# Attention beside a mixture of experts: projections and outputs' tail one column later, the gather split around the attention's addition

## The chip, the cores and the metric

One core of one Trainium2 chip. The metric is the device time of one execution in microseconds (us), the median of the runs. Engines carry their names in the profile: PE is TensorE (PEld its weight loads), DVE is VectorE, ACT is ScalarE, POOL is GpSimd, SP is the engine that only issues transfers.

## The reference, cut to what matters

```python
xn = layernorm(x)                     # x: (32, 256, 128), 8192 tokens of 128
# attention, 16 heads of 8
q, k, v = silu(xn @ Wq.T), silu(xn @ Wk.T), silu(xn @ Wv.T)
f = log_sigmoid(xn @ Wf.T);  k = k / max(norm(k), 1e-12)
S = exp(f) * S + outer(k, v)          # a scan over the 256 tokens of a sequence
o = q . S                             # per head
o = o * sigmoid(xn @ Wg1.T @ Wg2.T)
a = (o - mean(o)) / sqrt(var(o) + 1e-5) * ln_w @ Wo.T
# feed-forward, 8 experts, hidden 512, the best 2 of each token
w = softmax of the two largest of (xn @ Wg + bg)
m = sum over both of w_e * ((xn @ W0_e + b0_e) * silu(xn @ W1_e + b1_e) @ W2_e + b2_e)
out = x + a + m
```

## The kernel before, in words

**Front part.** The first 160 us normalise all tokens, route them, and sort the 16384 pairs of token and expert into blocks of 512 slots of one expert each (at most 39; this input fills 36). The normalised rows with the experts' weights go to memory (`xn_dram`), and the input is copied to `out` there.

**Main loop.** Every engine has its own program, and its order is written out by hand. `step(u, ...)` (one for each engine, run by `pairs_in_steps`, then once for u = 16) handles the attention of unit u, 512 tokens, and the blocks b = 2u and 2u + 1 of the experts. A step has eight columns v = 0 to 7. In column v VectorE takes part v of the recurrence: the scan (L1078), `hide` of the previous column's hidden chunk (L1049: bias added, times the gate), the product of keys and values for the next part (L1069), and the product of queries and state (L1087). Column v is also chunk c = v % 4 of block 2u + v // 4: TensorE's `up` makes the gate's product into bank 0 and then the other one, three matmuls each; ScalarE's `gate` (L725) reads bank 0, and only then may TensorE write the next gate's product there. In columns 1 and 5 TensorE first does `down` of the block before (L1330, L1332), and after `up` turns the next block's rows (`turn_slots`).

**Bank 7, handed round.** The projections of unit u + 1 (values V, decays F, queries Q, gates G), the turned outputs of unit u - 1 (`turn_outputs`) and their product with Wo (`output_product`) all use one bank of PSUM, `misc_ps`, in the order V, F, Q, turned, G, WO. `misc_done` counts what TensorE put there, `misc_read` what was taken out. In the step before the change TensorE does V, F, Q in columns 1 to 3, turned in 4, G in 5, WO in 7; ScalarE takes V, F, Q, G in the same columns (`values`, `decays`, `queries`, `gates`); `values` also stores its rows to memory (L750).

**The outputs' tail.** VectorE's `gate_o` (column 2) multiplies the collected output by its gate, `statistics_o` and `means_o` (column 5) take its mean and variance, ScalarE's `std_of_o` (column 6, L773) the square root and then loads SiLU's table again (`load_silu_table`, L695), VectorE's `inverse_std_o` (column 7, L1117) the reciprocal. ScalarE's `scale_outputs` (L782) scales the product with Wo, at the head of column 0 of the next step, into `attn`.

**GpSimd** issues all indirect transfers: `gather(b, q)` brings block b's rows into `slot_rows` (four transfers of 128 rows, L566), `scatter(b, q)` adds the finished rows of block b to `out` in memory (four, L578), `add_attention` adds a unit's `attn` to `out` (one transfer, L586). Additions to `out` may not be under way together, so `add_attention` waits for the landing of all scatters so far (`y_out`), `attention_added` waits for its landing (`attn_out`) before the next scatter, and a scatter waits for the landing of the one before it. The step's order is: addition for unit u - 2, gather of block 2u + 2, wait for the addition, scatter of 2u - 1, gather of 2u + 3, scatter of 2u. A gather waits for the tokens' list (`slot_tokens`, L743, columns 0 and 4), a scatter for `scale_rows` (L734 and L737, columns 2 and 6).

**SP** issues the loads, in this order in a step: keys of unit u + 1 (L458, L461), weights of block 2u + 1 (`load_up`, L439, 1 MB) and its second matrix and biases (L443 to L445), then a wait for the store of the values (`v_out`), four loads of values (L466, 256 KB each), weights of block 2u + 2 and the rest of that block, four more loads of values.

After step 16 come a last pair of blocks in a loop of its own, and then the addition for unit 15 and the last scatter.

Of the kernel before, what the change touches and what calls it, by code (L numbers as in the profile page):

```python
# [40 lines left out]
UNITS = T // UNIT  # L41
# [5 lines left out]
SUBS = BLOCK // P  # L47
# [19 lines left out]
def build(nc, x, w_proj, wg1, wg2t, wot, ln_w, gate_b, w0, w1, w2, biases, b2,  # L67
# [11 lines left out]
    with ExitStack() as ctx:  # L79
# [442 lines left out]
        def _(pool):  # L522
# [36 lines left out]
            def gather(b, q):  # L559

                wait(pool, xs_turned, b - 1)
                wait(pool, weight_ready, b - 1)
                pool.wait_ge(tokens_in_ready, b + 1)  # L563
                stand_apart(pool)
                for s in range(SUBS):
                    pool.indirect_dma_start(slot_rows[:, q, s], None, xn_dram,  # L566
                                            bass.IndirectOffsetOnAxis(tokens_in[:, q, s:s + 1], 0)
                                            ).then_inc(rows_in[q], 16)

# [24 lines left out]
            def step(u, par, k, first, full, more):  # L594
                b = 2 * u
                if exists(u - 2):
                    add_attention(u - 2, par, b - 1)
                gather(b + 2, 0)
                if exists(u - 2):
                    attention_added(u - 2)  # L600
                if not first:
                    scatter(b - 1, 1)
                gather(b + 3, 1)
                scatter(b, 0)
# [16 lines left out]
        def _(act):  # L621
# [164 lines left out]
            def step(u, par, k, first, full, more):  # L786
                for v in range(HD):
                    q, c = v // HC, v % HC
                    b = 2 * u + q
                    if v == 0 and exists(u - 2):  # L790
                        scale_outputs(u - 2, par)
                    if c == 2:
                        slot_high_part(b + 1, 1 - q)
                    gate(b, q, c, u)
                    if c == 0:
                        slot_tokens(b + 2, q)
                    if c == 2 and not (first and q == 0):
                        scale_rows(b - 1, 1 - q)
                    if c == 3:
                        slot_weights(b + 1, 1 - q, u + q)  # L800
                    if more:
                        if v == 1:
                            values(u + 1, 1 - par)
                        if v == 2:
                            decays(u + 1, 1 - par)
                        if v == 3:
                            queries(u + 1, 1 - par)
                        if v == 5:
                            gates(u + 1, 1 - par)
                    if v == 6 and not first:  # L810
                        std_of_o(u - 1)
# [32 lines left out]
        def _(dve):  # L844
# [286 lines left out]
            def step(u, par, k, first, full, more):  # L1131
                for v in range(HD):
# [17 lines left out]
                    if not first:  # L1150
                        if v == 2:
                            gate_o(u - 1, 1 - par)
                        if v == 5:
                            statistics_o(u - 1)
                            means_o(u - 1)
                        if v == 7:
                            inverse_std_o(u - 1)
# [9 lines left out]
            step(UNITS, 0, UNITS // 2, False, False, False)  # L1167
            pairs = all_pairs(dve)
# [10 lines left out]
        def _(pe):  # L1179
# [200 lines left out]
            def step(u, par, k, first, full, more):  # L1380
                for v in range(HD):
                    q, c = v // HC, v % HC
                    block_part(u, q, c, first and q == 0)
                    if more:
                        if 1 <= v < 4:
                            project(u + 1, (V, F, Q)[v - 1], (MISC_V, MISC_F, MISC_Q)[v - 1])
                        if v == 5:
                            project(u + 1, G, MISC_G)
                    else:
                        if v == 3:  # L1390
                            skip_misc(misc_at(u + 1, MISC_V), 3)
                        if v == 5:
                            skip_misc(misc_at(u + 1, MISC_G), 1)
                    if not first:
                        if v == 1:
                            collect_four(u - 1, 1 - par, 1)
                        if v == 4:
# [3 lines left out]
                    else:  # L1401
                        if v == 4:
# [85 lines left out]
```

## Time and profile before

| | us |
|---|---|
| median of 3 runs | 745.73 (745.46 to 746.1) |
| profiled execution | 752.79 |
| its span | 751.1 |
| mean granted clock of TensorE over the span | 0.938 |

The profile is of one execution. The span is the time from its first instruction to its last; the profiled execution's own time has a little around it. In a group's row stand the line, the engine, the operation, what is written and read, the count, then the busy time and the mean duration, then the idle time of the engine just before those instructions, with what ended most of it. `issue` there means that the engine waited for nothing that the profile shows. Transfers are issued on GpSimd in 1.1 to 1.6 us each and land later; GpSimd's durations are the issue, not the transfer.

### The profile page before, as it was taken

To read this page: it belongs to the slowest core of one execution; us is meant where nothing else is said; L and a number is where in the kernel's file an instruction comes from. 1 tells how busy PE (TensorE), PEld (TensorE's weight loads), DVE (VectorE), ACT (ScalarE), POOL (GpSimd) and SP (SyncE) were. 2 spreads that over 40 slices of the span, in tenths; PEclk is the share of its full clock that TensorE was granted. 3 is DMA by queue.
4 is the path that set the end of the run, shared out by engine and by line. 5 is a ranking of instruction groups with operands and counts; after the bars stand their busy time and mean duration, and the time that the engine had idled before them with its cause. 6 is when DMAs were issued, how large, how long until landed. Compare 5 with 4: busy or idle time off the path is not lost. (4 is left out here: it accounts for less than half of the span.)

```text
span 751.1 us, 12908 instructions
## 1 busy us (share of the span) xinstructions
PE 605.1 (81%) x3364; PEld 449.4 (60%) x3364; DVE 605.7 (81%) x1094; ACT 352.0 (47%) x794; POOL 451.6 (60%) x344
## 2 busy tenths in 40 slices
PE   0579667664998898987989889798988988989950
PEld 0456222343776677765777667676767766776840
DVE  6997899858798999898898999888999899954210
ACT  1225558842245544464443654435554365345420
POOL 0751000041476878768786686876768678787774
PEclk9999889957999999999999999999999999999995
DMA  9898374177889989889697998979989899656633
GB/s 259 303 317 288 118 219 131 50 208 233 248 202 198 242 202 254 209 199 262 153 270 173 237 251 186 260 162 226 235 195 262 189 226 242 166 108 134 168 58 31
DMA packets 102909, 151.55 MB, mean 202 GB/s; under 512 B 16738, under 2 KB 62932, under 8 KB 96980
## 3 DMA queue, kind: packets, MB, share of 16 engines
q1 hardware_dynamic: 64212, 118.45, 52.4%
q0 software_dynamic: 34048, 24.24, 23.6%
q10 hardware_dynamic: 4608, 8.39, 3.1%
q8 instruction: 16, 0.26, 0.2%
q14 instruction: 25, 0.20, 0.1%
HBM read 115.10 MB, written 40.13 MB: 207 GB/s over the span
## 5 line engine op out<-in xcount | busy, mean ns | idle before, releaser
L578 POOL DMA_INDIRECT out_rows<-y_rows,tokens_out x144 | 236.2, 1640 | 58.8 <-issue 44.9
L566 POOL DMA_INDIRECT slot_rows<-xn_dram,tokens_in x152 | 162.8, 1071 | 159.5 <-issue 133.6
L725 ACT ACTIVATE gated<-psum,bias_cur 128x512 f32<-128x512 f32 x144 | 98.6, 684 | 232.1 <-PE psum L1184 230.9
L1182 PE MATMUL psum<-xs_hi,w_cur 128*128 128x512 f32 x288 | 130.9, 455 | 53.2 <-ACT gated L725 38.2
L1078 DVE TENSOR_TENSOR_SCAN state<-decay,psum 128x512 f32<-128x512 f32 x128 | 155.5, 1215 | 9.8 <-DVE decay L1056 2.5
L1049 DVE SCALAR_TENSOR_TENSOR hidden<-psum,bias_cur,gated 128x512 f32<-128x512 f32 x144 | 106.2, 737 | 63.4 <-ACT gated L725 55.1
L1332 PE MATMUL psum<-w_cur,hidden 128*128 128x128 f32 x1152 | 154.6, 288 | 0.0
L1332 PEld LDWEIGHTS psum<-w_cur,hidden 128*128 128x128 f32 x1152 | 146.6, 199 | 1.3
L1182 PEld LDWEIGHTS psum<-xs_hi,w_cur 128*128 128x128 f32 x288 | 56.2, 195 | 109.7 <-issue 56.5
L1184 PE MATMUL psum<-xs_hi,w_cur 128*128 128x512 f32 x288 | 118.8, 412 | 0.0
L1183 PE MATMUL psum<-xs_lo,w_cur 128*128 128x512 f32 x288 | 118.5, 411 | 0.0
L1069 DVE TENSOR_TENSOR psum<-v_wide,k_cur 128x512 f32<-128x512 f32 x128 | 88.5, 691 | 2.8 <-DMA v_wide<-v_dram 2.7
L1087 DVE TENSOR_TENSOR q_state<-state,q_s 128x512 f32<-128x512 f32 x128 | 87.6, 685 | 0.0
L1184 PEld LDWEIGHTS psum<-xs_hi,w_cur 128*128 128x128 f32 x288 | 57.0, 198 | 13.9
L1183 PEld LDWEIGHTS psum<-xs_lo,w_cur 128*128 128x128 f32 x288 | 56.9, 198 | 7.6
L1182 PE MATMUL psum<-x_hi,proj_hi 128*128 128x512 f32 (+1 forms) x96 | 49.2, 513 | 4.0 <-SPq L473 1.7
L586 POOL DMA_DIRECT2D out_rows<-attn x16 | 22.2, 1389 | 46.5 <-DMA out_rows<-y_rows,tokens_out 32.8
L1330 PE MATMUL psum<-b_cur,pick 128*128 128x128 f32 x144 | 44.3, 308 | 3.9 <-DVE hidden L1049 3.2
L734 ACT ACTIVATE y_rows<-psum,weight_cur 128x128 f32<-128x128 f32 x144 | 40.8, 372 | 5.0 <-PE psum L1332 5.0
L1184 PE MATMUL psum<-x_hi,proj_lo 128*128 128x512 f32 (+1 forms) x96 | 42.1, 439 | 0.0
L1183 PE MATMUL psum<-x_lo,proj_hi 128*128 128x512 f32 (+1 forms) x96 | 42.1, 438 | 0.0
L1216 PE MATMUL psum<-ident,xn_all 128*128 128x128 f32 x64 | 16.9, 415 | 30.5 <-DVE xn_all L872 30.5
(151 smaller groups left out, 797.6 us busy)
## 6 DMA issues: line engine op xcount, KB each, us to landing
w_cur<-w_dram SPq DMA_DIRECT2D x37, 1024.0 KB, 7.5
v_wide<-v_dram SPq DMA_DIRECT2D x128, 256.0 KB, 5.8
w_cur<-in_w SPq DMA_DIRECT2D x37, 256.0 KB
w_dram<-w_cur SPq DMA_DIRECT2D x8, 1024.0 KB, 4.9
xn_dram<-xn_all SPq DMA_DIRECT2D x16, 272.0 KB, 5.0
xn_all<-in_x SPq DMA_DIRECT2D x16, 256.0 KB, 5.2
w_raw<-in_w SPq DMA_DIRECT2D x16, 256.0 KB, 5.3
out_rows<-in_x SPq DMA_DIRECT2D x8, 512.0 KB, 8.9
```

The source lines that it names most:

```text
L566: pool.indirect_dma_start(slot_rows[:, q, s], None, xn_dram, bass.IndirectOffsetOnAxis(tokens_in[:, q, s:s + 1], 0)).then_inc(rows_in[q], 16)
L578: pool.indirect_dma_start(out, bass.IndirectOffsetOnAxis(tokens_out[:, q, s:s + 1], 0), y_rows[:, q, s], None, compute_op=ALU.add).then_in ...
L725: act.activation(gated[:, c % 2], g_ps[c][:, :], ACT.Silu, bias=bias_cur[:, q, HC + c:HC + c + 1]).then_inc(gated_ready, 1)
L1049: dve.scalar_tensor_tensor(out=hidden[:, q, c], in0=h_ps[c][:, :], scalar=bias_cur[:, q, c:c + 1], in1=gated[:, c % 2], op0=add, op1=mul). ...
L1069: dve.tensor_tensor(kv_ps[:, :], v_wide[:, v], k_cur[:, par], mul).then_inc(kv_ready, 1)
L1078: dve.tensor_tensor_scan(state[:, v % 2], decay[:, par], kv_ps[:, :], 0.0, mul, add).then_inc(state_ready, 1)
L1087: dve.tensor_tensor(q_state[:, v], state[:, v % 2], q_s[:, par], mul).then_inc(qs_ready, 1)
L1182: pe.matmul(out_ps, w_h, x_h, start=True, stop=False)
L1183: pe.matmul(out_ps, w_h, x_l, start=False, stop=False)
L1184: return pe.matmul(out_ps, w_l, x_h, start=False, stop=True)
L1330: pe.matmul(rows_ps, pick2[:], b2_cur[:, q], start=True, stop=False)
L1332: ins = pe.matmul(rows_ps, hidden[:, q, c, P * s:P * s + P], w2_cur[:, q, c], start=False, stop=(c == HC - 1))
```

## The change

It moves work between the columns of a step, and nothing else. TensorE's V, F, Q, turned and G go from columns 1, 2, 3, 4, 5 to 2, 3, 4, 5, 6 (WO stays in 7), and ScalarE's readers with them. `scale_outputs` goes from ahead of gate 0 to behind gate 1. `gate_o` goes from column 2 to 3, statistics and means from 5 to 6, `std_of_o` from 6 to 7, where it stands behind gate 7. `inverse_std_o(u - 1)` leaves column 7; `inverse_std_o(u - 2)` stands in column 0 of the next step. On GpSimd, `gather` is cut in two: its waits and its first two transfers go ahead of the attention's addition, the other two behind it. The second gather of a step, and those of the last loop, are as before.

```diff
--- before.py
+++ after.py
@@ -556,16 +556,23 @@
             pool.wait_ge(pads_out, 32)
             pool.wait_ge(front_over, 1)
 
-            def gather(b, q):
+            def gather_begin(b, q):
 
                 wait(pool, xs_turned, b - 1)
                 wait(pool, weight_ready, b - 1)
                 pool.wait_ge(tokens_in_ready, b + 1)
                 stand_apart(pool)
-                for s in range(SUBS):
+                gather_subs(q, 0, SUBS // 2)
+
+            def gather_subs(q, first, end):
+                for s in range(first, end):
                     pool.indirect_dma_start(slot_rows[:, q, s], None, xn_dram,
                                             bass.IndirectOffsetOnAxis(tokens_in[:, q, s:s + 1], 0)
                                             ).then_inc(rows_in[q], 16)
+
+            def gather(b, q):
+                gather_begin(b, q)
+                gather_subs(q, SUBS // 2, SUBS)
 
             def scatter(b, q):
 
@@ -593,9 +600,10 @@
 
             def step(u, par, k, first, full, more):
                 b = 2 * u
+                gather_begin(b + 2, 0)
                 if exists(u - 2):
                     add_attention(u - 2, par, b - 1)
-                gather(b + 2, 0)
+                gather_subs(0, SUBS // 2, SUBS)
                 if exists(u - 2):
                     attention_added(u - 2)
                 if not first:
@@ -787,8 +795,6 @@
                 for v in range(HD):
                     q, c = v // HC, v % HC
                     b = 2 * u + q
-                    if v == 0 and exists(u - 2):
-                        scale_outputs(u - 2, par)
                     if c == 2:
                         slot_high_part(b + 1, 1 - q)
                     gate(b, q, c, u)
@@ -799,15 +805,17 @@
                     if c == 3:
                         slot_weights(b + 1, 1 - q, u + q)
                     if more:
-                        if v == 1:
+                        if v == 2:
                             values(u + 1, 1 - par)
-                        if v == 2:
+                        if v == 3:
                             decays(u + 1, 1 - par)
-                        if v == 3:
+                        if v == 4:
                             queries(u + 1, 1 - par)
-                        if v == 5:
+                        if v == 6:
                             gates(u + 1, 1 - par)
-                    if v == 6 and not first:
+                    if v == 1 and exists(u - 2):
+                        scale_outputs(u - 2, par)
+                    if v == 7 and not first:
                         std_of_o(u - 1)
 
             act.wait_ge(front_over, 1)
@@ -1148,13 +1156,13 @@
                     if v > 0 and full:
                         query_state(u, par, v - 1)
                     if not first:
-                        if v == 2:
+                        if v == 3:
                             gate_o(u - 1, 1 - par)
-                        if v == 5:
+                        if v == 6:
                             statistics_o(u - 1)
                             means_o(u - 1)
-                        if v == 7:
-                            inverse_std_o(u - 1)
+                    if v == 0 and exists(u - 2):
+                        inverse_std_o(u - 2)
                     if v == 7 and more:
                         reset_decay(u + 1, 1 - par)
 
@@ -1165,6 +1173,7 @@
             kv_product(0, 0, 0)
             pairs_in_steps(dve, step)
             step(UNITS, 0, UNITS // 2, False, False, False)
+            inverse_std_o(UNITS - 1)
             pairs = all_pairs(dve)
             with dve.Fori(UNITS + 1, pairs) as j:
                 for q in range(2):
@@ -1382,24 +1391,24 @@
                     q, c = v // HC, v % HC
                     block_part(u, q, c, first and q == 0)
                     if more:
-                        if 1 <= v < 4:
-                            project(u + 1, (V, F, Q)[v - 1], (MISC_V, MISC_F, MISC_Q)[v - 1])
-                        if v == 5:
+                        if 2 <= v < 5:
+                            project(u + 1, (V, F, Q)[v - 2], (MISC_V, MISC_F, MISC_Q)[v - 2])
+                        if v == 6:
                             project(u + 1, G, MISC_G)
                     else:
-                        if v == 3:
+                        if v == 4:
                             skip_misc(misc_at(u + 1, MISC_V), 3)
-                        if v == 5:
+                        if v == 6:
                             skip_misc(misc_at(u + 1, MISC_G), 1)
                     if not first:
                         if v == 1:
                             collect_four(u - 1, 1 - par, 1)
-                        if v == 4:
+                        if v == 5:
                             turn_outputs(u - 1)
                         if v == 7:
                             output_product(u - 1)
                     else:
-                        if v == 4:
+                        if v == 5:
                             skip_misc(misc_at(u - 1, MISC_TURN), 1)
                         if v == 7:
                             skip_misc(misc_at(u - 1, MISC_WO), 1)
```

## Rows read from the trace of the kernel before

**Rows 1.** The page, its head and its first part: busy time by engine.
```profile
span 751.1 us, 12908 instructions
PE 605.1 (81%) x3364; PEld 449.4 (60%) x3364; DVE 605.7 (81%) x1094; ACT 352.0 (47%) x794; POOL 451.6 (60%) x344
```

**Rows 2.** The page, fourth part: the chain that ended last, by engine.
```profile
POOL 6%; issue 3%; DMA 1%; POOLq 0%
```

**Rows 3.** Groups of GpSimd, 239.4 to 679.3 us: busy, mean ns | idle before.
```profile
L578 POOL DMA_INDIRECT out_rows<-y_rows,tokens_out x112 | 184.8, 1650 | 37.2 <-issue 34.1 <-DMA out_rows<-y_rows,tokens_out 3.1
L566 POOL DMA_INDIRECT slot_rows<-xn_dram,tokens_in x112 | 123.0, 1098 | 34.1 <-issue 31.0 <-ACT tokens_out L737 1.2 <-DMA out_rows<-attn 0.9
L586 POOL DMA_DIRECT2D out_rows<-attn x14 | 19.5, 1390 | 41.6 <-DMA out_rows<-y_rows,tokens_out 30.5 <-issue 11.1
```

**Rows 4.** Timeline of GpSimd, step 8: start, duration, [idle before <-releaser].
```profile
424.91 1.60 POOL L578 DMA_INDIRECT out_rows<-y_rows,tokens_out  x1 [0.30 <-issue]
429.04 1.40 POOL L586 DMA_DIRECT2D out_rows<-attn  x1 [2.52 <-DMA out_rows<-y_rows,tokens_out]
...
436.14 1.64 POOL L578 DMA_INDIRECT out_rows<-y_rows,tokens_out  x1 [0.30 <-issue]
```

**Rows 5.** Timeline of GpSimd, step 7 and the kernel's end.
```profile
398.18 1.39 POOL L586 DMA_DIRECT2D out_rows<-attn  x1 [3.46 <-DMA out_rows<-y_rows,tokens_out]
...
403.81 1.16 POOL L566 DMA_INDIRECT slot_rows<-xn_dram,tokens_in  x1 [0.30 <-DMA out_rows<-attn]
...
739.15 1.64 POOL L578 DMA_INDIRECT out_rows<-y_rows,tokens_out  x1 [3.96 <-DMA out_rows<-attn]
```

**Rows 6.** Groups of VectorE, 262 to 637 us, twelve steps.
```profile
L1049 DVE SCALAR_TENSOR_TENSOR hidden<-psum,bias_cur,gated 128x512 f32<-128x512 f32 x96 | 70.6, 735 | 20.6 <-ACT gated L725 20.5
...
L1095 DVE SCALAR_TENSOR_TENSOR o_s<-gate_t,psum 128x512 f32<-128x512 f32 x12 | 8.3, 688 | 4.6 <-PE psum L1354 4.6
```

**Rows 7.** Timeline of ScalarE, end of step 7 and start of step 8.
```profile
416.82 1.28 ACT L773 ACT_TABLE_LOAD   x1
...
419.83 0.67 ACT L725 ACTIVATE gated<-psum,bias_cur 128x512 f32<-128x512 f32 x1
...
420.50 1.13 ACT L782 ACTIVATE attn<-psum,rstd_o 128x128 f32<-128x128 f32 x4
```

**Rows 8.** Timeline of TensorE, column 0 of steps 7 and 8, column 1 of step 8.
```profile
388.80 0.80 PE L1182 MATMUL psum<-xs_hi,w_cur 128*128 128x512 f32 x1 [2.26 <-ACT gated L725]
...
420.56 0.49 PE L1182 MATMUL psum<-xs_hi,w_cur 128*128 128x512 f32 x1 [2.25 <-ACT gated L725]
...
425.99 0.48 PE L1182 MATMUL psum<-xs_hi,w_cur 128*128 128x512 f32 x1
```

**Rows 9.** Timeline of VectorE, column 2 of step 7, columns 0 and 2 of step 8.
```profile
397.51 0.75 DVE L1049 SCALAR_TENSOR_TENSOR hidden<-psum,bias_cur,gated 128x512 f32<-128x512 f32 x1 [2.29 <-ACT gated L725]
...
419.33 1.22 DVE L1078 TENSOR_TENSOR_SCAN state<-decay,psum 128x512 f32<-128x512 f32 x1 [0.25 <-DVE decay L1056]
...
427.75 0.75 DVE L1049 SCALAR_TENSOR_TENSOR hidden<-psum,bias_cur,gated 128x512 f32<-128x512 f32 x1 [0.75 <-ACT gated L725]
```

**Rows 10.** SP's load of the weights: its issue in step 8, and line 439's landing times.
```profile
436.07 0.34 SPq L439 DMA_DIRECT2D w_cur<-w_dram  x1
...
DMA to landing us min/median/max: 4.9/7.5/9.4
```

**Rows 11.** Windows: PE, PEld, DVE, ACT, POOL busy, granted clock, DMA share, GB/s.
```profile
262.10:292.10 30.00, 27.37 (x168) 21.45 (x168) 28.19 (x48) 15.86 (x38) 22.84 (x17) 1.00 0.93 227
292.10:323.70 31.60, 28.74 (x168) 22.55 (x168) 28.21 (x48) 16.07 (x38) 23.60 (x18) 0.95 0.91 222
...
427.30:431.30 4.00, 4.00 (x24) 2.39 (x23) 3.15 (x5) 2.16 (x5) 1.96 (x2) 1.00 0.56 148
...
439.30:443.30 4.00, 4.00 (x30) 3.27 (x33) 3.81 (x13) 0.69 (x1) 3.39 (x3) 1.00 1.01 308
```

## The prediction

> **What bounds the kernel now.** I read the page first: VectorE and TensorE are busy 81% of the span, GpSimd only 60% [rows 1], which points away from GpSimd. The chain that ended last says otherwise: it is made of GpSimd and its issue time [rows 2]. So I read GpSimd's groups over fourteen periods of the main loop, from one addition of the attention to the one fourteen steps later [rows 3]: 439.9 us, 31.42 us a step. The reader is to add up idle time there. A gather costs 1.10 us and a scatter 1.65 us; the idle time before each is 34.1/112 = 0.30 and 37.2/112 = 0.33 us, the plain gap between two instructions. Only the addition of the attention waits: 41.6/14 = 2.97 us, for the previous scatter to land. A step is 8 x (1.10 + 0.30) + 8 x (1.65 + 0.33) + 1.39 + 2.97 = 31.4 us: all of the period. GpSimd's queue is full without a hole for any other engine; it is the bound, though it is "74% busy".
>
> A second loop stands just below it. VectorE works in columns (eight a step); over twelve steps (375 us) it idles 20.6 us for ScalarE's gate and 4.6 us before the gated output [rows 6]. Without both, a step is (375 - 25.2)/12 = 29.1 us. The wait comes from TensorE. In column 7 ScalarE does the square root with its two table loads ahead of gate 7: 416.82 to 419.83, 3.0 us [rows 7]. TensorE stands 2.25 us for that gate [rows 8], then has block b-1's down product in front of column 1, and VectorE pays 0.75 us in column 2 [rows 9]. In other steps the granted clock falls after the same gap: the matmul at 388.80 takes 0.80 us where that at 420.56 takes 0.49 [rows 8], and the wait is 2.29 us [rows 9]. A step at clock 1.00 has 30.0 us, at 0.95 31.6 us [rows 11].
>
> **The change, part by part.** No instruction is added or removed; all is order.
>
> *Gather in halves.* Now, after the last scatter of block b-2, the addition stands 2.52 us [rows 4] to 3.46 us [rows 5] for the landing. After the change two gathers stand there, 2 x (1.10 + 0.30) = 2.8 us. Of the mean 2.97 us 0.17 are left, less than the plain 0.30; of 3.46 us 0.66 are left. I take 0.4 on average, so 2.97 - 0.4 = 2.57 us saved. The bounds are 0.3 and 0.7 us.
>
> *What is late next.* The wait for the addition's own landing now has two gathers as cover, where it had four (5.6 us, and the scatter then started 0.30 us after the last gather [rows 4]). Uncovered it is shown once, at the end, where little else is under way: 3.96 us idle [rows 5]. In the loop the row at 403.81 names the landing as its releaser: 403.81 - 399.57 = 4.24 us after the addition's end [rows 5]. So 3.96 - 2.8 = 1.16 to 4.24 - 2.8 = 1.44 us idle, less the plain 0.30: 0.86 to 1.14 us new. I take 1.14, the row of the loop. The bound below is 0; above it is 2.6 us (gathers ahead of it in the queue delay it by all that they cover). Queued behind this wait are both scatters and the other gather.
>
> *The sum for GpSimd:* 2.57 - 1.14 = 1.43 us a step. There are 15 such steps (u = 2 to 16; the sixteenth addition is after the loops and is untouched): 21.4 us. A step becomes 30.0 us.
>
> *Outputs' tail.* Scaling the outputs (1.13 us [rows 7]) moves from ahead of gate 0 to behind gate 1, some 8.9 us into the step. The addition needs it; it comes at 429.04 - 419.33 = 9.7 us into the step [rows 4, 9] and in the new order hardly sooner, so that costs nothing while GpSimd is the late one. If GpSimd were early it would wait here, but then it is no bound.
>
> *Square root behind gate 7, reciprocal into column 0.* Gate 7 is free 3 us sooner and TensorE's 2.25 us go. The 3.0 us now stand ahead of gate 0; TensorE does not need gate 0 until the down product is through, 4 us (it ends at 425.99 [rows 8]). The down product can begin once VectorE has hidden block b-1's last part, scan 1.2 + 0.75 us into column 0; then 4.0 for down, 0.9 for the next product, 0.75 for the gate: 7.6 us, and VectorE asks for it after two columns of 3.2 us and a scan, 7.6 us. The wait in column 2 falls to 0 to 0.2 us. In column 6 the same tight sum now holds, as the statistics (1.2 us of cover in column 5) move one later: 0 to 0.2 us. VectorE's loop then takes 29.1 to 29.5 us a step, under GpSimd's 30.0. Cost and gain on the path: nothing. Gate 0 is done about 3.15 us into the step and VectorE asks for it at 4.4 us: 1.3 us of slack.
>
> The Trainium skill, page "ScalarE: Activation LUTs", section "What ACT_TABLE_LOAD costs", prices a switch of table at about 2.66 us, a drain of 1.38 us included; the row shows two loads, the root and the probe in 3.0 us, so this trace does not agree. By that rule the two switches take an estimated 5.8 us, gate 0 comes 1.5 us too late for VectorE, its step is 30.7 us and the gain falls to about 11 us.
>
> *Projections one column later.* The copy of the values and their store to memory move some 3.2 us later. SP waits for that store ahead of four value loads and, behind them, the next pair's weights: now at 436.07 - 419.33 = 16.7 us into the step [rows 9, 10], then at 20. They land 7.5 us later (4.9 to 9.4 [rows 10]): 27.4 us, at most 29.4. TensorE can use them from 28.4 on and needs them by about 30.5 before the down product slips. Cost nothing, with 1 us to spare at the worst row: the thinnest cover in the change.
>
> **Against the measurement.** The profiled execution took 752.8 us (span 751.1 and 1.7 around it). 752.8 - 21.4 = 731.4 us. It lies 7.1 us above the median of the runs, 745.7; the forecast for the median is 745.7 - 21.4 = 724.3, called 725. A measurement of this kernel can tell about 0.2% (1.5 us) from no change.
>
> **The rivals.**
> - *The DMA engines hold it.* Over a step they are busy 0.91 to 0.93; a stretch of 4 us with scatters and loads has 1.01, the one around the addition 0.56 [rows 11]. The same bytes in 30.0 us make 0.95 to 0.97. Then the landings that GpSimd and TensorE wait for stretch by about 0.6 us each: GpSimd's step 30.7, the gain 11 us, 735 us. For it: the share. Against: the new halves use the very hole. The Trainium skill, page "Trainium Kernel Development and Optimization", section "Key Constraints", says that DMAs from SP, ScalarE and GpSimd run on the same 16 engines and interleave; no row here shows those queues apart.
> - *VectorE becomes the bound.* If the addition's landing is covered (new wait near 0.3), GpSimd's step is 28.9, VectorE's 29.3 holds: 15 x 2.1 = 32 us, 714 us. Against it: both rows of the landing are longer than two gathers.
> - *The wait only moves.* If the two gathers delay the addition's landing by what they take, the wait behind it is 2.6 us above plain and nothing is won: 745 us.
> - *Slower: SP's queue.* If the weights land later than 30.5 us into the step, TensorE idles over 2 us there, the granted clock falls as it does now (2.29 - 0.75 = 1.5 us), and every 1 us later costs VectorE 1 us. At 31.5 us (issued at 21, landing in 10.5): 1.9 + 1.5 us on 29.1 is 32.5 us a step, 15 x 1.1 = 16 us longer, 762 us. It decides from a landing of some 31 us on. For it: DMA engines busy 0.91 and more, and a landing of 9.4 us. Against: that is the longest of the run [rows 10].
>
> **How the numbers follow.** Forecast 0.52, DMA 0.20, VectorE 0.12, wait moved 0.08, SP 0.08. The first three are faster by over 0.2%: 0.84; within: 0.08; slower: 0.08. The forecast's own bounds: saved 2.27 to 2.67, new wait 0.86 to 1.6 us: 15 x 0.67 to 15 x 1.81, 719 to 736 us. With VectorE's case below and the DMA case above, with its stretch up to 1 us: 712 to 740.
>
> **What would show it.** In the changed profile: the idle time before the addition near 0.3 to 0.7 us and its releaser gone; before the first scatter behind it 1.2 to 1.5 us with the attention's landing as releaser; its starts 30.0 us apart; TensorE's 2.25 us at column 0 gone, the clock near 1.00 in every step; VectorE's wait in column 2 under 0.5 us; GpSimd's idle time otherwise plain. Wrong if GpSimd's instructions begin to wait for ScalarE's copies (another engine bounds), if the wait behind the addition is above 2 us, or if TensorE waits for w_cur's load.

## The result, and the profile after

The changed kernel takes 742.4 us (median of 11 runs, 736.3 to 747.1); the kernel before took 746.1 us in the same measurement (11 runs, 743.8 to 749.5). The ratio is 0.995, 95% interval 0.992 to 0.997: faster, by 4 us where 21 were forecast. (Every ratio in this document is of the fast runs alone, those within 1.5% of the fastest of their kernel, while the medians take in all runs, so some ratios differ from the quotient of the two medians.) The changed kernel also spreads more than the old one: in two later measurements its medians were 748.2 and 747.2 us.

The profiled execution of the changed kernel took 747.1 us. It was the slowest of its 11 runs; the one read before also stood above the median of its own. The page, its head and first part:

```profile
span 745.4 us, 12902 instructions
PE 603.3 (81%) x3363; PEld 449.9 (60%) x3364; DVE 606.9 (81%) x1094; ACT 353.0 (47%) x794; POOL 453.9 (61%) x344
```

The busy times are those of before within 3 us [rows 1]: the same work, in 5.7 us less. GpSimd's groups over fourteen periods, 244.3 to 673.6 us, answer to [rows 3]:

```profile
L585 POOL DMA_INDIRECT out_rows<-y_rows,tokens_out x112 | 186.6, 1666 | 61.9 <-issue 29.9 <-DMA out_rows<-attn 24.0 <-DMA out_rows<-y_rows,tokens_out 8.1
...
L593 POOL DMA_DIRECT2D out_rows<-attn x14 | 20.1, 1439 | 7.3 <-ACT attn L790 4.4 <-issue 2.9
```

Fourteen periods take 429.3 us, 30.67 us a step, against 31.42. Three things are to be seen. The wait ahead of the addition is gone: of the 7.3 us left, 3.2 stand before the very first addition (below), so some 0.3 us a step remain of 2.97, nearly all of it before the next four additions. The addition's own landing is now waited for behind it, 24.0 us in fourteen steps, where [rows 3] had no such wait at the scatters. And scatters wait for an earlier scatter's landing for 8.1 us, where it was 3.1.

GpSimd's timeline, at the first addition, at the eleventh, and behind the fourteenth, which is that of step 15:

```profile
244.33 1.41 POOL L593 DMA_DIRECT2D out_rows<-attn  x1 [3.17 <-ACT attn L790]
...
552.19 1.45 POOL L593 DMA_DIRECT2D out_rows<-attn  x1
...
558.78 1.62 POOL L585 DMA_INDIRECT out_rows<-y_rows,tokens_out  x1 [2.41 <-DMA out_rows<-attn]
...
650.57 1.62 POOL L585 DMA_INDIRECT out_rows<-y_rows,tokens_out  x1 [3.65 <-DMA out_rows<-attn]
```

The row at 552.19 has no bracket: it starts as the gather ahead of it ends. The scatter at 558.78 waits 2.41 us, where 1.44 were forecast (1.14 new and the plain 0.30). SP's queue in the same step, and the weights ahead of the fourteenth addition:

```profile
553.34 2.93 SPq L466 DMA_DIRECT2D v_wide<-v_dram  x4
557.50 0.34 SPq L439 DMA_DIRECT2D w_cur<-w_dram  x1
...
560.56 2.93 SPq L466 DMA_DIRECT2D v_wide<-v_dram  x4
...
642.42 0.34 SPq L439 DMA_DIRECT2D w_cur<-w_dram  x1
```

Two batches of four value loads stand 7.2 us apart, with the weights between them. Over the thirteen steps in which they are issued the distance is 6.2 to 7.4 us; in the kernel before it is 8.9 to 10.7 (10.7 in step 8, at 431.91 and 442.58). The first batch starts 1.15 us behind the addition, and the second 1.8 us behind the first of the four scatters that follow. Over all these steps the second batch comes 4.5 us behind that scatter on average, where it was 6.9 before. So GpSimd's transfers and SP's loads lie closer together.

How long the scatter waits for the addition depends on how close the loads come. In ten steps the first value load is issued 1.3 us or more behind the addition, and the scatter waits 0.87 to 1.73 us (1.27 on average). In the three steps in which it is issued 1.0 to 1.2 us behind, the wait is 2.41 to 2.72. In the fourteenth no value load is issued at all; the weights are, 0.3 us ahead of the addition at 642.75, and the wait is 3.65 us, the longest in the loop. So the weights alone can stretch it, and not the value loads only.

TensorE, which answers to [rows 8], in step 3 (264.2 to 295.1 us), the fallen clock among it, and at the same place in step 6:

```profile
266.14 0.33 PE L1339 MATMUL psum<-b_cur,pick 128*128 128x128 f32 x1 [1.77 <-DVE hidden L1057]
...
267.77 2.02 PE L1341 MATMUL psum<-w_cur,hidden 128*128 128x128 f32 x8
...
270.94 1.11 PE L1341 MATMUL psum<-w_cur,hidden 128*128 128x128 f32 x8
...
359.19 0.33 PE L1339 MATMUL psum<-b_cur,pick 128*128 128x128 f32 x1 [1.90 <-DVE hidden L1057]
```

The 2.25 us for gate 7 are gone, but TensorE stands again 1.77 us, now for VectorE's last hidden part of block b-1, and eight matmuls of the down product behind it take 2.02 us where eight of the same kind take 1.11 later: for most of them the clock is at 1.2 GHz, the lower of its two levels, instead of 2.4. In step 6 the gap is 1.90 us and the clock stays up: the down product behind it takes 4.0 us. So a gap of this size does not lower it every time. Where it falls, VectorE pays for it in column 2, as in [rows 9]:

```profile
273.56 0.75 DVE L1057 SCALAR_TENSOR_TENSOR hidden<-psum,bias_cur,gated 128x512 f32<-128x512 f32 x1 [1.80 <-ACT gated L733]
```

Windows of one step each, columns as in [rows 11]. TensorE stands some 1.8 us at this place in both (1.73 in step 2, 1.90 in step 6), and the clock falls in the first alone.

```profile
233.40:264.20 30.80, 28.93 (x169) 23.18 (x168) 28.14 (x47) 15.82 (x38) 21.81 (x17) 0.94 0.86 216
357.30:386.70 29.40, 27.25 (x168) 21.56 (x168) 28.18 (x47) 15.90 (x38) 22.51 (x16) 1.00 0.97 236
```

**Where the 5.7 us come from.** The front part of the kernel, which the change doesn't touch, ended 2.0 us later in this execution (first scatter at 202.87 us, 200.91 before). From there to the first addition it takes 41.5 us, 38.6 before: 2.9 more. Fourteen periods take 10.6 us less. From the fifteenth addition to the end there is no difference (71.7 us each). 2.0 + 2.9 - 10.6 = -5.7 us.

### The profile page after: what moved, and what is told of

Same layout as the page of the kernel before. It is cut to its first block and busy times, and to the rows that moved or that the text cites. A ratio compares the mean times of both kernels' runs of the same rounds, so it can differ in the third digit from the quotient of the medians.

```text
span 745.4 us, 12902 instructions
## 1 busy us (share of the span) xinstructions
PE 603.3 (81%) x3363; PEld 449.9 (60%) x3364; DVE 606.9 (81%) x1094; ACT 353.0 (47%) x794; POOL 453.9 (61%) x344
## 5 line engine op out<-in xcount | busy, mean ns | idle before, releaser
L1341 PE MATMUL psum<-w_cur,hidden 128*128 128x128 f32 x1152 | 159.7, 294 | 0.0
L1341 PEld LDWEIGHTS psum<-w_cur,hidden 128*128 128x128 f32 x1152 | 150.7, 204 | 0.2
L1191 PE MATMUL psum<-xs_hi,w_cur 128*128 128x512 f32 x288 | 126.7, 440 | 17.3 <-issue 10.4
L1192 PE MATMUL psum<-xs_lo,w_cur 128*128 128x512 f32 x288 | 115.5, 401 | 0.0
L1193 PE MATMUL psum<-xs_hi,w_cur 128*128 128x512 f32 x288 | 115.2, 400 | 0.0
L1191 PEld LDWEIGHTS psum<-xs_hi,w_cur 128*128 128x128 f32 x288 | 55.1, 191 | 65.5 <-issue 44.4
L1339 PE MATMUL psum<-b_cur,pick 128*128 128x128 f32 x144 | 46.0, 320 | 26.3 <-DVE hidden L1057 26.3
L1193 PEld LDWEIGHTS psum<-xs_hi,w_cur 128*128 128x128 f32 x288 | 55.2, 192 | 13.6
L1339 PEld LDWEIGHTS psum<-b_cur,pick 128*128 128x128 f32 x144 | 29.3, 204 | 38.2 <-DVE hidden L1057 20.8
L1191 PE MATMUL psum<-x_hi,proj_hi 128*128 128x512 f32 (+1 forms) x96 | 46.5, 484 | 4.1 <-SPq L473 1.7
```

What stands on the lines that cost most here:

```text
L1191: pe.matmul(out_ps, w_h, x_h, start=True, stop=False)
L1192: pe.matmul(out_ps, w_h, x_l, start=False, stop=False)
L1193: return pe.matmul(out_ps, w_l, x_h, start=False, stop=True)
L1339: pe.matmul(rows_ps, pick2[:], b2_cur[:, q], start=True, stop=False)
L1341: ins = pe.matmul(rows_ps, hidden[:, q, c, P * s:P * s + P], w2_cur[:, q, c], start=False, stop=(c == HC - 1))
```

## The experiments

Each was measured beside the kernel before. "Split" is GpSimd's part of the change, "columns' move" all the rest.

**First: the parts apart.** Split alone keeps only this hunk and the functions that it calls; columns' move alone is the change without it.

```diff
-                if exists(u - 2):
-                    add_attention(u - 2, par, b - 1)
-                gather(b + 2, 0)
+                gather_begin(b + 2, 0)
+                if exists(u - 2):
+                    add_attention(u - 2, par, b - 1)
+                gather_subs(0, SUBS // 2, SUBS)
```

> The kernel before with the gather's split alone, columns as before. Theory 1 (two loops of nearly the same length, GpSimd's and the one of ScalarE, TensorE and VectorE; the split shortens the first only): the second still takes about 31 us a step, because the 2.25 us gap in column 0 and the lower clock after it stay; 743 to 746 us, the addition's period 31.0 to 31.3. Theory 2 (GpSimd alone is the bound): the split brings all there is, 738 to 742 us, period 30.5.

Measured: 739.5 us (before 749.0), ratio 0.989 (0.984 to 0.993). GpSimd, 235 to 670 us:

```profile
L585 POOL DMA_INDIRECT out_rows<-y_rows,tokens_out x112 | 185.5, 1656 | 65.0 <-issue 32.7 <-ACT tokens_out L745 19.9 <-DMA out_rows<-attn 10.8
```

> The changed kernel with the gather whole again behind the addition: the columns' move alone. Theory 1: GpSimd's wait of 2.97 us ahead of the addition stays, its period stays near 31.3; 744 to 747 us. A rival (the step's own chain was the bound, and the columns' move brings the gain): 741 to 743 us as in the full change.

Measured: 760.3 us (before 749.0), ratio 1.014 (1.010 to 1.018): slower. GpSimd from 240 to 670 us:

```profile
L578 POOL DMA_INDIRECT out_rows<-y_rows,tokens_out x106 | 175.8, 1658 | 49.4 <-issue 28.7 <-DMA out_rows<-y_rows,tokens_out 20.4 <-PE psum L1310 0.3
...
L586 POOL DMA_DIRECT2D out_rows<-attn x13 | 18.1, 1390 | 36.9 <-DMA out_rows<-y_rows,tokens_out 31.0 <-issue 5.9
```

TensorE in the waits of the same kernel, 235 to 670 us (total, times, longest):

```profile
PE psum L1310 <- DMA slot_rows<-xn_dram,tokens_in: 33.7, 14, 5.3
```

What follows: the split is worth about 9 us alone, and the columns' move loses 11 us alone. The split's time is the one that the second theory gave (GpSimd alone bounds, 738 to 742 us); for the columns' move neither theory had a loss at all. With the split alone GpSimd begins to wait for ScalarE's copies (19.9 us): it is no longer the only bound, which the second theory had it be. The 10.8 us for the addition's landing are not comparable with the 24.0 of the full change. The first scatter behind the addition stands idle for 25.4 us in fourteen steps, as long as there, but in eight of them ScalarE's copy came after the landing and the wait is put down to the copy. With the columns' move alone the wait ahead of the addition stays as it was (36.9 us), and a second one joins it: 20.4 us in which scatters wait for the other parity's scatter to land. TensorE then waits for gathered rows; the gathers stand in the delayed queue. The load of the weights is not what is late: TensorE waited 0.6 us in all for it.

**Second: fill TensorE's gap.** In the full change, the product that goes through anyway in column 0 is done three times, so that TensorE has work in the 1.8 us ahead of the down product. Nothing computed changes.

```diff
+                    if i == 0 and c == 0 and q == 0:
+                        for _ in range(2):
+                            product3(...)
                     product3(...).then_inc(signal, 1)
```

> The changed kernel with six more matmuls in column 0 (the second product of chunk 0 of each even block is computed three times into the same bank, 1.4 us at full clock) where TensorE idles 1.2 to 2.0 us ahead of the down product. Output unchanged. Theory 1: the gap falls below 0.7 us, the clock stays at its upper level, VectorE's 1.8 us in column 2 of the first ten steps go, and GpSimd alone is left as the bound; 736 to 740 us. Theory 2 (GpSimd alone is the bound): no change, 742. A third (added work is on TensorE's path): 744 or more.

Measured: 740.2 us (before 749.0), ratio 0.986 (0.983 to 0.990), against a median of 748.2 us for the full change on the same chip, run again as it was:

> The changed kernel as it is, measured beside the others. All theories: 3 to 5 us below the kernel before, 0.995 of it. In the profile the attention's addition every 30.7 us; low clock and a wait of 1.8 us in column 2 in the steps where TensorE idled 1.7 to 2.0 us ahead of the down product; waits of 1.0 to 3.6 us for the addition's landing.

Measured for that one: 748.2 us, 734.2 to 752.6 in six runs, ratio 0.987 (0.979 to 0.995), which rests on two of the six. So the added work made TensorE no slower, but that it gains is not shown here: the two ratios are level, and the 8 us between the medians lie within the spread of the unfilled kernel. Nor do the two profiled executions tell them apart. The waits of 1.8 us in column 2 are in neither, though the filled one has three of 1.3 to 1.5 us, and GpSimd's scatters wait about as long for the addition's landing (30.6 us filled, 29.5 unfilled) and for each other (13.7 and 14.7). Only beside the other two measurements of the full change (0.995 and, below, 0.996, both with intervals from 0.992 up) is 0.986 (0.983 to 0.990) the lower. The last experiment decides it.

**Third: is it the value loads?** Each value load of the second batch (parts 4 to 7) is cut to an eighth of its width, in the kernel before, in the columns' move alone, and (in a later measurement) in the full change. These kernels leave out the rest of the rows, so their output is not that of the reference; they tell the time of the loads alone.

```diff
-                sp.dma_start(v_wide[:, v], rows...broadcast_to([H, HD, UNIT]))
+                n = UNIT if v < HD // 2 or isinstance(u, int) and u == 0 else UNIT // 8
+                sp.dma_start(v_wide[:, v, 0:n], rows[:, 0:n]...broadcast_to([H, HD, n]))
```

> The kernel before with the second batch of value loads (parts 4 to 7 of a unit, 1 MB) cut to one eighth of its columns from unit 1 on; the rest of those parts' products is left out of date. Theory L (GpSimd is held by landings that the second batch of value loads stretches): the odd scatter's landing falls from 4.5 to about 3 us, GpSimd gains nothing where it only waits ahead of the addition; 735 to 746 us.

Measured: 748.2 us (before 750.4), ratio 0.997 (0.994 to 1.000), above the 735 to 746 us expected.

> The columns' move alone with the same cut of the second batch of value loads. Theory L: the move's loss of 11 us comes from the odd scatter landing beside that batch (6.2 us after its issue against 4.5), and the even scatter waiting for it (20.4 us in 14 steps against 3.1); without the batch the landing is about 3 us, that wait is plain, and the kernel comes within 3 us of the kernel before with the same cut. Rival C (the columns' order itself is slower, by what ScalarE or TensorE waits): the difference of some 11 us stays.

Measured: 748.6 us (before 750.4), ratio 0.998 (0.995 to 1.001). GpSimd's scatters in it, 240 to 670 us:

```profile
L579 POOL DMA_INDIRECT out_rows<-y_rows,tokens_out x112 | 182.7, 1631 | 35.9 <-issue 34.1 <-DMA out_rows<-attn 1.8
```

> The changed kernel with the second batch of value loads (parts 4 to 7) cut to one eighth of its columns from unit 1 on; those parts' products are left out of date. Theory L (the value loads beside GpSimd's scatter and addition take what the split gives): the odd scatter lands in about 3 us, no wait of the even scatter for it, 730 to 738 us. Rival (the scaling of the outputs in column 1 and the clock hold it): 740 to 745, hardly below the changed kernel.

Measured: 736.8 us (before 750.2), ratio 0.984 (0.978 to 0.989). Its scatters, 240 to 670 us:

```profile
L586 POOL DMA_INDIRECT out_rows<-y_rows,tokens_out x112 | 186.1, 1661 | 53.3 <-issue 30.0 <-DMA out_rows<-attn 19.3 <-DMA out_rows<-y_rows,tokens_out 3.6
```

Beside it, the full change once more:

> The changed kernel again, as the yardstick for the two beside it: 0.995 to 1.0 of the kernel before.

Measured: 747.2 us (742.0 to 759.7 in 13 runs), ratio 0.996 (0.992 to 0.999).

What follows: the same cut is worth 2 us in the kernel before, 11 to 12 us in the columns' move alone, and 9 to 10 us in the full change. The 20.4 us of scatters waiting for scatters are gone from the row. So the engines' new order by itself loses nothing; the loss of the columns' move is those loads beside GpSimd's transfers. In that kernel the second batch comes 3.1 us behind the first scatter on average, against 6.9 before; with the cut it is 3.5, so the loads are issued as close as ever and only carry less.

**Fourth: hold the second batch back.** The same loads, whole, but SP issues parts 4 to 7 only when VectorE is further on.

```diff
+                        else:
+                            sp.wait_ge(qs_ready, HD * u + 6)
+                            stand_apart(sp)
                         for v in range(4 * q, 4 * q + 4):
```

> The changed kernel with the second batch of value loads held on SP until VectorE's sixth product with the queries of the step (about 24.5 us into the step in place of 22.1). Nothing left out. Theory L: the odd scatter lands sooner (below 5 us after its issue), GpSimd's waits for landings get shorter; 734 to 741 us, 3 to 8 below the changed kernel's. Rival C: no change. If the later loads then keep VectorE waiting: slower.

Measured: 742.2 us (before 750.4), ratio 0.988 (0.985 to 0.992). That is just above the 734 to 741 us expected. The scatters' waits for the addition are 21.2 us and for each other 5.9 (24.0 and 8.1 without the hold), and the second batch comes 6.7 us behind the first scatter again: some of the way, without leaving anything out.

**Fifth: fill the gap with the split alone.** There TensorE's 2.25 us in column 7 are as before; two more products in column 7 fill them.

```diff
+                    if i == 0 and c == 3 and q == 1:
+                        for _ in range(2):
+                            product3(...)
                     product3(...).then_inc(signal, 1)
```

> The gather's split alone, with six more matmuls in column 7 (the second product of chunk 3 of each odd block computed three times) in the 2.25 us that TensorE waits for gate 7. Output unchanged. Theory H (in the split kernel the step's own chain is the bound, and half its steps pay 1.5 us because the clock falls after that gap): the clock stays up, column 2 always waits about 0.8 us, steps of 30.2 us; 730 to 736 us against 739 to 741 of the split alone. Rival: GpSimd is the bound there, no change.

Measured: 767.9 us (before 750.4), ratio 1.024 (1.018 to 1.029): slower by 17.5 us than the kernel before, where split alone is faster by 9.5, and a gain was expected. The profiled execution has the highest granted clock so far (0.950 over the span, 0.924 for split alone) and the worst time. GpSimd's scatters, 240 to 670 us:

```profile
L585 POOL DMA_INDIRECT out_rows<-y_rows,tokens_out x104 | 173.0, 1663 | 85.3 <-DMA out_rows<-attn 57.6 <-issue 26.8 <-PE psum L1317 0.6
```

Its timeline at an early and a late addition:

```profile
237.60 1.44 POOL L593 DMA_DIRECT2D out_rows<-attn  x1
...
243.58 1.93 POOL L585 DMA_INDIRECT out_rows<-y_rows,tokens_out  x1 [1.84 <-DMA out_rows<-attn]
...
630.22 1.45 POOL L593 DMA_DIRECT2D out_rows<-attn  x1
...
641.39 1.62 POOL L585 DMA_INDIRECT out_rows<-y_rows,tokens_out  x1 [6.65 <-DMA out_rows<-attn]
```

One addition and its landing take 5.98 us from start to the next scatter early, and 11.17 us late. The addition had fallen back, from some 9 us after column 0 to 14 and more within four steps, where the value loads and the weights are issued. To tell whether that meeting is the cause, the first batch (parts 0 to 3) was cut in the same kernel, as the second was above:

```diff
+                n = UNIT if v >= HD // 2 or isinstance(u, int) and u == 0 else UNIT // 8
```

> split_fill (768 us) with the first batch of value loads (parts 0 to 3 of a unit) cut to one eighth of its columns from unit 1 on; their products are left out of date. Theory F (the addition's landing takes long only where it falls beside the value and weight loads, and a step's chain that is faster than GpSimd lets GpSimd fall back into them): the addition lands in under 4 us, GpSimd stays within 12 us of the step's start; 730 to 742 us. Rival (the added matmuls themselves are in the way): stays above 755.

Measured: 731.8 us (before 748.5), ratio 0.977 (0.972 to 0.981). GpSimd's scatters wait 20.5 us for the addition instead of 57.6, none of these waits is longer than 1.9 us, and from the fourth step with one on, the addition stays 11.1 to 11.3 us after column 0. Then the loads were left whole, and SP held the first batch until the addition had landed:

```diff
                             sp.wait_ge(v_out, 16 * u + 32)
+                            if exists(u - 2):
+                                stand_apart(sp)
+                                sp.wait_ge(attn_out, 16 * (u - 1))
```

> The split alone, and SP holds the first batch of value loads until the addition of this step has landed. Nothing left out. In the split kernel the addition mostly lands before that batch anyway (14.5 us into the step): 736 to 741 us, as the split alone or a little below. If the held loads delay the weights behind them: above 745.

Measured: 739.6 us (before 748.5), ratio 0.986 (0.980 to 0.991): as split alone, in which the loads are issued 2.7 us or more behind the addition anyway.

> split_fill with the same hold on SP. Theory F: the collision with the value loads is impossible and most of the loss against the split alone goes; 730 to 745 us. If the loss stays (above 755), the landing is stretched by something else, or the weights come late in its place (TensorE then waits for w_cur's load).

Measured: 745.1 us (735.4 to 752.4 in 12 runs, before 748.5), ratio 0.994 (0.989 to 0.998): some 21 us better than without the hold (745.1 less 748.5 against 767.9 less 750.4), though with a wide spread that nothing here accounts for. In the profiled execution the addition again falls back to 16 us after column 0 in one step, and yet no scatter waits more than 2.0 us for its landing.

> The changed kernel with the same hold on SP. Theory F: the waits for the addition's landing (24.0 us in 14 steps) fall to about 17; 736 to 742 us. Rival: the values and the weights behind them, already late in this kernel, come later still and TensorE waits for w_cur's load: 745 or more.

Measured: 747.4 us (before 748.5), ratio 0.995 (0.991 to 0.999): nothing won, where 736 to 742 us were expected. What the rival said came true. The weights stand behind the held values in SP's queue, and TensorE waits 9.7 us for them (1.2 without the hold). There was also little to win: the addition's landing costs 22.5 us, of which 18.3 in thirteen steps (0.96 to 1.97 each, close to the ten quiet steps of the full change) and 4.22 in the one in which only weights are issued, 1.5 us behind the addition.

**Last: both mends at once.** The full change with the filling of the second experiment and the hold of the fourth, that is

```diff
+                    if i == 0 and c == 0 and q == 0:
...
+                            sp.wait_ge(qs_ready, HD * u + 6)
```

> The changed kernel with the six added matmuls of fill2 and the held second batch of after_late; nothing left out. If both effects add: 732 to 737 us. Theory F (a faster chain makes GpSimd fall back into the loads): no gain over after_late, 740 to 744.

Measured: 734.4 us (732.6 to 737.0 in six runs, before 750.2), ratio 0.979 (0.974 to 0.984): faster than either of the two kernels, with the narrow spread back and nothing left out. Its scatters, 240 to 670 us:

```profile
L588 POOL DMA_INDIRECT out_rows<-y_rows,tokens_out x112 | 182.1, 1626 | 60.0 <-issue 29.7 <-DMA out_rows<-attn 28.1 <-DMA out_rows<-y_rows,tokens_out 2.3
```

The scatters hardly wait for one another any more (2.3 us for 8.1), and the clock is 1.00 in each of the thirteen steps. The addition's landing still costs 28.1 us, 4.7 of them in the step in which only weights are issued. Against the hold alone (0.988, 0.985 to 0.992, measured apart) the filling is worth another 0.9%. So the two mends add up: one removes a stall of TensorE, the other moves the second batch away from the scatters.

## Why the prediction was right and wrong

**The bound, and the gather in halves: right for this wait.** The wait ahead of the addition fell from 2.97 to some 0.3 us (forecast 0.4), and the split alone brings 9 us. But the reading that GpSimd is the one bound held only until the first microsecond was won: in split alone it waits 19.9 us for ScalarE's copies. The second loop "just below it" was counted at 29.1 to 29.5 us only with the columns' move; without that move a step still takes 31.6 us whenever the clock falls [rows 11] and 30.0 to 30.3 otherwise. With the split alone that makes 30.6 us on average, and GpSimd's period is 30.6 us too.

**What is late next: the mechanism right, the size short.** The new wait measures 24.0/14 = 1.71 us, 1.41 above the plain 0.30, where 1.14 was taken. Both rows behind the 1.14 [rows 5] are of landings with no value load close by. In ten steps like these it was priced well, even a little high: 0.97 above the plain gap. The whole excess is in the last four, 2.81 us each, in which value loads or weights are issued near the addition. There the prediction's own sign of being wrong, a wait above 2 us, came true.

**Projections one column later: the step that failed.** It said "Cost nothing, with 1 us to spare" and asked only whether TensorE would get its weights in time. It did: that wait is 1.2 us in all. What the step didn't ask is what else SP's loads would lie beside. The store of the values comes later and moves the first batch of value loads back, while the second comes no later: 8.9 to 10.7 us apart before, 6.2 to 7.4 after. The second batch now falls among the scatters of one parity, and the scatters of the other parity wait for these to land: 20.4 us in the columns' move alone, 8.1 in the full change, 3.1 before. Cutting the second batch removes all of the columns' loss (748.6 against 748.2 us) and 9 to 10 us of the full change, of the 17 that it lacks of the forecast. That this meeting costs the time is shown; that the later store alone brings it about is not, as the projections were never moved by themselves. The prediction had named the DMA engines as a rival, with 735 us, on a busy share spread evenly over the step; the loss was of that kind but local and larger. The Trainium skill, page "Trainium Kernel Development and Optimization", section "Key Constraints", says that transfers issued from SP, ScalarE and GpSimd all run on the same 16 engines and interleave. The runs with cut loads agree, as far as they can show that queues share something: with nothing but SP's loads cut, GpSimd's waits for its own landings fall from 24.0 + 8.1 to 19.3 + 3.6 us in the full change, and from 20.4 to nothing in the columns' move alone.

**Square root behind gate 7: half right.** The 2.25 us gap went, and ScalarE was in time. But the step concluded that the gap goes "and the wait in column 2 falls to 0 to 0.2 us", and did not ask what TensorE does between gate 0's product and the down product. The product now ends sooner, and VectorE's last hidden part does not: the down product begins 1.9 us into the step either way, by the prediction's own sum (1.2 + 0.75). So TensorE stands 1.77 us at that place, the clock falls again in step 3, the down product takes 5.66 us (266.14 to 271.80) instead of 4.0, and 1.80 us come out in column 2. This holds in six of thirteen steps, of 30.9 to 31.2 us. Of the other seven, with gaps of 0.84 to 1.90 us, five take 29.5 to 29.7, just above what VectorE's loop was forecast at, and two take 30.3 and 31.5, with TensorE waiting 1.5 and 2.9 us in them for gathered rows. Of the price of the tables, the rule of the Trainium skill (page "ScalarE: Activation LUTs", section "What ACT_TABLE_LOAD costs", some 2.66 us a switch) was weighed and not taken: after the change the first load stands at 262.37 and the gate behind both at 265.39, 3.0 us for the two, so the trace still doesn't agree with it, and gate 0 is not late.

**Outputs' tail: right in the loop, missed once.** Scaled outputs behind gate 1 are ready in time when GpSimd is late, as the step said. At the first addition GpSimd is not late, and it waits 3.17 us, where it had waited 2.89 for the scatter; the step had written "If GpSimd were early it would wait here", and still the sum counted fifteen gains. There are fourteen and one loss.

**The sum.** Forecast 1.43 us a step, measured 0.75. The difference: 0.27 for the addition's landing, 0.36 for scatters waiting for scatters ((8.1 - 3.1)/14), 0.14 for longer instructions on GpSimd, less 0.10 won ahead of the addition. Over fourteen periods that is 10.6 us instead of 20.0; in place of the fifteenth gain stand the 2.9 us lost at the start.

**What stays open.** The projections' move and the move of the outputs' tail were not tried apart, so how they share the loss isn't known. Why the changed kernel spreads so widely (736 to 747, 734 to 753, 742 to 760 us) isn't shown either, but the traces say where: three executions of it were profiled, and their fourteen periods take 429.3, 434.0 and 444.8 us, while the scatters wait 32, 44 and 54 us in all for the two kinds of landing. The clock doesn't order them: it is below 1.00 in six, two and eight of thirteen steps. What sends an execution one way or the other no run here isolates.

## What to carry to other kernels

When a step moves a store or a load, ask not only who waits for it but which transfers it will now lie beside, and price the landings of those by rows taken in such a crowd, not in a quiet place. When a stall is removed, follow the engine that stood there to the next thing that it needs: a gap that only changes its releaser gives back nothing. When a wait changes its releaser, compare the idle time at that place and not the releaser's share. And measure the parts of a bundled change apart: here one part won 9 us and the other lost 11 alone, and holding one batch of loads and filling one gap made 4 us into 16.

## What the runs showed of the hardware that wasn't expected

A kernel with the higher granted clock can be much slower. Filling TensorE's gap in the split alone raised the clock from 0.924 to 0.950 (profiled executions) and the time from 739.5 to 767.9 us. With the other engines faster, GpSimd's addition slipped beside the value loads: its landing then held the next scatter for up to 6.65 us, against 1.84 us early in the same run, and the addition stayed 14 to 16 us after column 0 from then on. With the first batch of loads cut, the same kernel took 731.8 us.

Extra matmuls can be free, or better. Six more in each step of the changed kernel made it no slower (0.986 of the kernel before, and 0.987 without them beside it). On top of the held loads they took it from 0.988 to 0.979, as they fill a gap behind which, when the clock falls, eight matmuls take 2.02 us instead of 1.11.

The same landing is held up only by loads that start close to it. The accumulating write of the attention let the next scatter go after a wait of 0.87 to 1.73 us when the nearest value load was issued 1.3 us or more behind it, of 2.41 to 2.72 at 1.0 to 1.2 us, and of 3.65 with a load of weights (1 MB) issued 0.3 us ahead of it. These are the steps of one execution.
